# Layer-2 mixer: one GpSimd power operation for the heads' inverse root mean squares

**Profiler page.** The page is one execution under the profiler, slowest core; times in us unless marked ns, Lnnn a source line. Parts: engine busy times, 40 slices in busy tenths (PEclk is TensorE's granted clock), DMA queues, the critical chain, the costliest instruction groups (busy, mean ns, idle before and its releaser), DMA issues. The chain is left out here.

```text
span 874.4 us, 10991 instructions; the slowest of 8 cores (870.5 to 874.4 us)
## 1 busy us (share of the span) xinstructions
PE 646.5 (74%) x3061; PEld 387.8 (44%) x3071; DVE 630.0 (72%) x1653; ACT 440.6 (50%) x1341; POOL 355.2 (41%) x374
## 2 busy tenths in 40 slices
PE   4779959949753888988898966878983077975475
PEld 1547743236621322333333323535651077975264
DVE  4541156353468999999998893686766999998645
ACT  3433437812245635555555532465544888887012
POOL 1270000003105999998998761200004982035200
PEclk9879978958975999999999997877875555555655
DMA  7800060000017966766558620000000000000100
GB/s 225 231 0 1 1 192 2 1 1 1 1 27 173 247 211 189 216 191 195 188 174 177 159 48 0 1 0 1 2 1 1 1 1 1 1 1 1 49 1 13
DMA packets 27093, 64.01 MB, mean 73 GB/s; under 512 B 3724, under 2 KB 6680, under 8 KB 26904
## 3 DMA queue, kind: packets, MB, share of 16 engines
q1 hardware_dynamic: 26760, 63.17, 25.6%
q10 hardware_dynamic: 272, 0.13, 0.1%
HBM read 62.11 MB, written 0.79 MB: 72 GB/s over the span
## 5 line engine op out<-in xcount | busy, mean ns | idle before, releaser
L1644 POOL TENSOR_TENSOR L_W<-l2a_in_row,l2a_uT 128x512 f32<-128x512 f32 x128 | 159.2, 1268 | 33.9 <-DVEq L1821 33.6
L1863 DVE TENSOR_TENSOR_SCAN L_W<-psum,L_W 128x1024 f32<-128x1024 f32 (+1 forms) x82 | 147.1, 1812 | 14.6 <-ACT psum L1583 11.9
L2489 DVE TENSOR_TENSOR_SCAN psum<-psum,l3a_ring 128x42 f32<-128x42 f32 (+1 forms) x768 | 131.8, 237 | 1.0 <-POOL l3a_ring L2429 0.8
L2411 ACT ACTIVATE l3a_ring<-psum 128x21 f32<-128x21 f32 (+1 forms) x768 | 118.0, 191 | 16.9 <-DVE psum L2489 3.6
L1473 PE MATMUL psum<-l2a_products,ident 128*128 128x512 f32 x256 | 125.7, 615 | 0.3
L1583 ACT ACTIVATE psum<-l2a_deltaT,side_by_side 128x511 f32<-128x511 f32 x128 | 83.7, 683 | 64.5 <-DVE L_W L1863 64.4
L2387 PE MATMUL psum<-l3a_ring,L_W 128*128 128x64 f32 x384 | 82.6, 407 | 44.3 <-ACT l3a_ring L2411 44.3
L2387 PEld LDWEIGHTS psum<-l3a_ring,L_W 128*128 128x128 f32 x384 | 82.1, 333 | 45.3 <-issue 34.0
L1669 POOL TENSOR_TENSOR l2a_products<-L_W,l2a_out_row 128x512 f32<-128x512 f32 x51 | 64.8, 1270 | 25.0 <-DVE L_W L1863 23.1
L1473 PEld LDWEIGHTS psum<-l2a_products,ident 128*128 128x128 f32 x256 | 48.0, 195 | 45.5 <-issue 39.6
L1610 ACT ACTIVATE l2a_exps<-psum 128x512 f32<-128x512 f32 x64 | 38.2, 597 | 43.5 <-PE psum L1437 34.7
(11 more groups left out here) (524 smaller groups left out, 1191.3 us busy)
## 6 DMA issues: line engine op xcount, KB each, us to landing
l2a_in_row<-l2a_row_store SPq DMA_DIRECT2D x64, 512.0 KB, 4.0
l2a_out_row<-l2a_row_store SPq DMA_DIRECT2D x51, 256.0 KB, 3.9
side_by_side<-in_side_by_side_dram SPq DMA_DIRECT2D x1, 2321.0 KB
L_W<-in_L_ffn_W_dram SPq DMA_DIRECT2D x1, 2048.0 KB
L_W<-in_L_ffn_wi_dram SPq DMA_DIRECT2D x1, 2048.0 KB, 10.9
l0a_wmod<-in_L_wmod_dram SPq DMA_DIRECT2D x4, 384.0 KB, 8.4
l3b_mask<-_ffn_attention_mask_dram SPq DMA_DIRECT2D x1, 1024.0 KB, 5.1
turned<-in_turned_dram SPq DMA_DIRECT2D x1, 512.0 KB, 7.5
```

Of the source, the lines that this page charges most:

```text
L1644: nc.gpsimd.tensor_tensor(inputs[:, n % INPUTS, :], in_row[:, p % LOADS_IN, n % 2, :], uT[:, :], ALU.mult)\
L1863: nc.vector.tensor_tensor_scan(state[p % STATES][:, rows, :].rearrange(both), decay[:, rows, :].rearrange(both), inputs[:, at + rows.start ...
L2411: nc.scalar.activation(ring[:, (t + 1) % RING, own, 0], pre[c][:, own, 1], ACT.Tanh).then_inc(step_done[c], 1)
L2489: nc.vector.tensor_tensor_scan(pre[c][:, own, :].rearrange(flat), decay[:, own, :].rearrange(flat), ring[:, t % RING, own, :].rearrange(fl ...
```

**Starting point.**

- time, median of 3 runs: 870.69 us (869.77 to 888.38)
- profiled execution, its own time: 876.27 us
- its span, slowest core: 874.4 us (cores 870.5 to 874.4)
- busy: TensorE, VectorE, ScalarE, GpSimd: 74%, 72%, 50%, 41%
- granted TensorE clock, mean of the cores: 0.782 to 0.792
- stretch from the heads' mean squares to the first product of the scan: 249.56 to 272.41 us

**Task.**

```python
def rms(x, w):
    return x * jax.lax.rsqrt(jnp.mean(x * x, axis=-1, keepdims=True) + EPS) * w
...
xa = rms(x, norm_attn_w)
q = (xa @ Wq).reshape(B, L, H, hd).transpose(0, 2, 1, 3)
k = (xa @ Wk).reshape(B, L, KVH, hd).transpose(0, 2, 1, 3)
...
q = rms(q, qn_w)
k = rms(k, kn_w)
q = q * cos + rotate_half(q) * sin
k = k * cos + rotate_half(k) * sin
...
xn = rms(x, ssm_norm_w)
sel = jax.nn.sigmoid((xn @ Wsel + bsel) * sel_gate)
xn = xn * sel
imp = jax.nn.sigmoid(xn @ Wimp + bimp)
delta = jax.nn.softplus(dr @ Wdt + bdt)
gate = jax.nn.sigmoid(xn @ Wg + bg)
xn = xn * gate
...                       # the scan over the tokens, 128 states; the attention; the output
```

**Modification.** The mean squares of the 80 heads, with their epsilon, are still made by VectorE. Before, ScalarE took their square root and VectorE the reciprocal of it. After, GpSimd raises them to the power -0.5, with one operation of two tensors, the second filled with -0.5 ahead of time, and VectorE waits for that before it multiplies the heads. ScalarE's root of the heads falls away, and the counter of its roots is renumbered.

```diff
@@ -1293,11 +1293,12 @@
         xf_ready, xf_turned, xfT_ready = L.counter("xf_ready"), L.counter("xf_turned"), L.counter("xfT_ready")
         up_made, silu_ready, hidden_ready = L.counter("up_made"), L.counter("silu_ready"), L.counter("hidden_ready")
         ff_made = L.counter("ff_made")
+        msq_ready, heads_scaled = L.counter("msq_ready"), L.counter("heads_scaled")
         weights_gated, middle_ready, x_ready = L.counter("weights_gated"), L.counter("middle_ready"), L.counter("x_ready")
 
         identb = sb("identb", [P, P], BF16)
         ms = sb("ms", [P, NT])
-        msq = sb("msq", [P, NT * QK])
+        msq, minus_half = sb("msq", [P, NT * QK]), sb("minus_half", [P, NT * QK])
         xr = sb("xr", [P, NT, P])
         xaT, xnT = sb("xaT", [P, T]), sb("xnT", [P, T])
         qkv = sb("qkv", [P, NT, (H + 2 * KV) * HD])
@@ -1551,7 +1552,6 @@
                 for k in range(2):
                     nc.scalar.activation(qkv[:, 2 * k:2 * k + 2, :], bank[k][:, 0:384].rearrange("p (j c) -> p j c", j=2), ACT.Copy)\
                         .then_inc(qkv_ready, 1)
-                root(2, msq[:, :])
                 act.wait_ge(in_made, 2)
                 nc.scalar.activation(drT[:, :], bank[2][0:R, :], ACT.Copy).then_inc(rows_copied, 1)
                 nc.scalar.activation(sel[:, :], bank[5][:, :], ACT.Sigmoid, scale=col('sel_gate'), bias=sel_bias[:, :])\
@@ -1611,7 +1611,7 @@
                             .then_inc(exps_ready, 1)
                 act.wait_ge(att_turned, 1)
                 nc.scalar.activation(attT[:, :], value_bank[0][:, :], ACT.Copy).then_inc(attT_ready, 1)
-                root(3, ms[:, :])
+                root(2, ms[:, :])
                 for f in range(FC):
                     act.wait_ge(up_made, f + 1)
                     nc.scalar.activation(hidden[:, f, :], bank[f % 2][:, :], ACT.Silu).then_inc(silu_ready, 1)
@@ -1633,6 +1633,10 @@
                 nc.gpsimd.memset(v_ones[:, :, :, HD:HD + 1], 1.0)
                 pool.drain()
                 pool.sem_inc(constants_ready, 1)
+                nc.gpsimd.memset(minus_half[:, :], -0.5)
+                pool.drain()
+                pool.wait_ge(msq_ready, 1)
+                nc.gpsimd.tensor_tensor(msq[:, :], msq[:, :], minus_half[:, :], ALU.pow).then_inc(heads_scaled, 1)
                 pool.wait_ge(scan_inputs, 1)
                 pool.wait_ge(split_ready, 1)
                 def make_inputs(p):
@@ -1741,10 +1745,8 @@
                 dve.drain()
                 nc.vector.reduce_sum(msq[:, :].rearrange("p (j h) -> p j h", j=NT), rot[:, :, :, :], axis=AX.X)
                 dve.drain()
-                nc.vector.tensor_scalar(msq[:, :], msq[:, :], 1.0 / HD, EPS, ALU.mult, ALU.add).then_inc(ms_ready, 1)
-                dve.wait_ge(ms_root, 2)
-                nc.vector.reciprocal(msq[:, :], msq[:, :])
-                dve.drain()
+                nc.vector.tensor_scalar(msq[:, :], msq[:, :], 1.0 / HD, EPS, ALU.mult, ALU.add).then_inc(msq_ready, 1)
+                dve.wait_ge(heads_scaled, 1)
                 heads = qk.rearrange("p j (h d) -> p j h d", d=HD)
                 nc.vector.tensor_tensor(heads, heads, bc(msq[:, :].rearrange("p (j h) -> p j h", j=NT).unsqueeze(3), [P, NT, QK, HD]),
                                         ALU.mult)
@@ -1893,7 +1895,7 @@
                                                in1=m.h[:, :, :], op0=ALU.mult, op1=ALU.add).then_inc(middle_ready, 1)
                 dve.drain()
                 mean_squares(m.h)
-                normed(3, m.h[:, :, :])
+                normed(2, m.h[:, :, :])
                 dve.wait_ge(xf_turned, 1)
                 nc.vector.tensor_scalar(xaT[:, :], bank[7][:, :], col('norm_ffn_w'), None, ALU.mult).then_inc(xfT_ready, 1)
                 for f in range(FC):
```

**Effect.** New time over old: 1.0098, so slower.

| | before | after |
|---|---|---|
| time, median | 870.59 us (4 runs) | 879.02 us (4 runs, 878.34 to 879.68) |
| ratio | | 1.0098, 95% interval 1.0082 to 1.0114 |
| span of the profiled execution, slowest core | 874.4 us | 877.1 us (core 7) |

A forecast was written before the change was run, and what follows sets the result against it. The prediction took a chain of dependent steps through VectorE, not any engine's throughput, as the bound: 4 us power + 0.2 handovers - 1.07 removed = about +3.1 us on 870.7, so 874 us, range 870 to 884.

The forecast's parts named there:

- its largest term: Price of GpSimd's power of 80 columns between mean squares and heads' product, taken as 4 us.
- the chain through VectorE sets the pace: From heads' scaling to selection product and scan: VectorE sets the pace; a later start passes nearly whole to the end.
- What is removed and the handovers: Between mean squares and heads' product: 1.07 us of root, handover and reciprocal removed, about 0.2 us of GpSimd handovers added.
- The price of the power: GpSimd's power of 80 columns ahead of the heads' product: no row prices it, 4 us added in the sum.
- the far side: GpSimd's power made element by element would cost 20 us or more; slower by over 2% had chance 0.09.
- the scan behind is shifted and not stretched, and the delay passes whole to the end: Scan behind the heads' product: only shifted, so the delay, about +3.1 us, passes nearly whole to the end.

**Why the time lay in the range, although its largest term was wrong.**

**The main cause of the 8.4 us (879.02 for 870.59) is VectorE's wait for the power.** One power of 128x80 on GpSimd takes 13.17 us, and VectorE waits 13.3 us where root, handover and reciprocal took 1.07. With the same power running beside the kernel's own root and reciprocal, and nobody waiting for it, the kernel took 870.49 us (before: 870.42 beside it); with VectorE's use of it put off behind 11.5 us of its other steps, 871.18 us; with a product where the power was, 869.80 us; with the power made twice, 896.34 us.

**That the chain through VectorE sets the pace: right.** I argued that the selection's sigmoid is ready before VectorE, and that the scan's first product waits for VectorE's last split. In the changed kernel the sigmoid is ready 13 us early, the gate matmuls and the scan wait, and the heads' product and the scan's first product keep their distance (21.3 us, before 21.6).

**What is removed and the handovers: right.** 1.07 us fall away. The two handovers cost about 0.1 us, taken as 0.2: with a plain product in place of the power the way over GpSimd and back was 0.47 us, 0.35 of it the product.

**The price of the power: wrong, and the step that failed.** I took 4 us for the power of 80 columns; no row priced one, and no run shows 4 us. It took 13.17 us, 9.2 more, or 160 ns a column and 0.40 us fixed (two halves of 40 columns took 6.77 and 6.81 us). Between 80 columns (352 ns) and 512 (1266 ns) a product costs 2.1 ns a column, so the power goes at 75 times a product's pace by the column, and the whole operation takes 37 times as long. I had set 20 us for a power made element by element as the far side; 13 us lies between. The Trainium skill, "GPSIMD Engine Reference" (section "Performance versus the Vector engine"), puts an operation of two tensors at about 2.6 cycles an element for each core at 1.2 GHz; the 2.1 ns of the product agree with it, and by the same clock 160 ns are an estimate of 190 cycles for one column.

**That the scan behind is shifted and not stretched, and the delay passes whole to the end: wrong by 4.6 us, the other way.** The sum with the right price would have been 13.17 + 0.1 - 1.07 = 12.2 us, thus 882.8 us; the kernel took 879.02, which is 3.8 less. Between the profile with the power unwaited and the changed one, both slowest cores having their mean squares at 252.2, the scan's first product came 287.04 - 274.41 = 12.6 us later (0.4 of it behind the heads' product, where the gate matmuls had a granted clock of 0.50 against 0.64), and the rest took 590.1 us for 594.7. Together 12.6 - 4.6 = 8.0 us. The 4.6 us lie in stages that the change does not touch: 1.3 behind the scan, with TensorE's granted clock at 0.87 for 0.80, 2.2 in the feed-forward half, with 0.90 for 0.89, and 1.0 in the last stage. Waiting alone does not bring it: the same wait filled with plain products took 883.22 us, on a chip where the changed kernel took 879.01. Averaged over the eight cores instead of taken from the slowest, those products cost 12.1 us and the changed kernel 7.9.

**What of this was luck.** The range, 870 to 884, would have held without the time given back, since 882.8 lies in it. It had room for a power of up to 884 - 870.7 + 1.07 - 0.2 = 14.2 us, which is more than three times the 4 us taken, and the 13.17 us lie near that end. That the time came within 5.0 us of the 874 forecast, and not 8.8 above it, is luck: the time given back has no place in the prediction.

**Open:** why the stages behind the wait got the better clock in the changed kernel on 15 of 16 profiled cores, and not with eleven plain products. The work in them is the same, and starts within 0.4 us of the same time behind the mean squares. The granted clock goes with it, but no run sets the clock by itself, so that it causes the difference is argued and not shown.

**What to carry to other kernels.**

An operation that no row of the profile prices should be given a range as wide as the ignorance, and its engine's price for simple operations says nothing of it: here 75 times a product's. Before a step is moved to an idle engine, ask what it takes there and whether anybody waits: the same 13 us of GpSimd cost 8.4 us in VectorE's chain and nothing once VectorE had other work to do first. And where only the slowest of eight cores counts, look at every core's stretches: a core that gets a lower clock somewhere behind the change can add or hide some 4 to 6 us.

**What the runs showed of the hardware that was not expected.**

- GpSimd's power of two tensors: 0.40 us and 160 ns a column of 128 float32 values; no first-use price (6.77 and 6.81 us for two halves of 40, 13.17 and 13.13 for two of 80).
- Identical work of all the kernels, from the scan's first product to the end, took from 589.6 to 597.3 us on different cores, leaving out the profile of the kernel before; in the stretches compared the granted clock of TensorE differed too. The time was not in step with a delay ahead of it: heads' products that started 4.9, 10.8, 12.2 and 25.5 us later gave 2.8, 12.7, 8.5 and 25.7 us by their ratios, and 12.2 filled with plain products gave 11.8.
- GpSimd's product of 128x512 float32 did not have one price: the scan's products took 1.27 us, and one of a tile with itself 1.04. That the two inputs are one tile is not shown to be the reason, since a product of two tiles of this size in layer 3 took 1.04 us as well.
- In one profile all eight cores were granted 0.81 in the feed-forward half, which then took 106.0 us on the slowest core instead of 99.2 to 101.5.
